# Node features, score weights and logits beside the edge-list work of the set-up; table steps moved into the rounds; turns counted by product and shift

**Profile.** The page is one execution under the profiler, slowest core; times in us unless marked ns, Lnnn a source line. Parts: engine busy times, 40 slices in busy tenths (PEclk is TensorE's granted clock), DMA queues, the critical chain, the costliest instruction groups (busy, mean ns, idle before and its releaser), DMA issues. The chain is left out here.

```text
span 2889.0 us, 67437 instructions
## 1 busy us (share of the span) xinstructions
PE 2167.5 (75%) x14142; PEld 1645.9 (57%) x14143; DVE 1905.9 (66%) x7116; ACT 665.2 (23%) x1204; POOL 1725.0 (60%) x1777
## 2 busy tenths in 40 slices
PE   0298989888898889886699856666666666666658
PEld 0255555555555555555699745555555555555547
DVE  7577777777777777774566555655565655555655
ACT  0333333333333333331100112222221222222210
POOL 0377777777777777760001146777767777777622
PEclk6599999999999999996699755566665655565558
DMA  1244554545454545552100023333333333333320
GB/s 43 68 125 137 139 142 129 142 129 142 129 143 129 142 130 141 139 127 75 32 1 2 15 63 77 82 83 83 84 78 84 84 82 81 84 83 83 78 46 12
DMA packets 433015, 264.84 MB, mean 92 GB/s; under 512 B 342821, under 2 KB 384660, under 8 KB 432948
## 3 DMA queue, kind: packets, MB, share of 16 engines
q0 software_dynamic: 68544, 171.40, 22.5%
q1 hardware_dynamic: 294418, 50.75, 9.2%
q10 hardware_dynamic: 69986, 41.88, 4.9%
HBM read 227.37 MB, written 15.97 MB: 84 GB/s over the span
## 5 line engine op out<-in xcount | busy, mean ns | idle before, releaser
L940 POOL DMA_INDIRECT edges_rows<-table,edges_idx x888 | 880.7, 992 | 302.0 <-issue 217.0
L2182 POOL DMA_INDIRECT all_arena<-table_kv,edges_idx x810 | 780.6, 964 | 301.3 <-issue 226.6
L1118 PE MATMUL edges_radial_ps<-edges_rows,edges_into_w 128*128 x1776 | 461.8, 396 | 101.6 <-SPq L957 75.3
L2394 PE MATMUL edges_acc<-edges_values,edges_into 128*128 128x136 f32 x1848 | 467.6, 417 | 11.7 <-DMA edges_values<-in_edge_attr 10.4
L1027 DVE TENSOR_SCALAR edges_cell<-first_ramp,first_strip_key,first_key 128x400 bf16<-128x400 f16 x1184 | 456.2, 385 | 0.0
L1118 PEld LDWEIGHTS edges_radial_ps<-edges_rows,edges_into_w 128*128 128x128 f32 x1776 | 319.3, 190 | 229.3 <-issue 188.9
L2394 PEld LDWEIGHTS edges_acc<-edges_values,edges_into 128*128 128x128 f32 x1848 | 387.0, 296 | 38.9 <-DVE edges_values L2286 20.1
L2364 PE MATMUL edges_t_ps<-all_ident,edges_into 128*128 128x128 bf16 x930 | 144.7, 287 | 344.6 <-DVE edges_into L2259 338.1
L1026 DVE TENSOR_SCALAR edges_low<-first_places,first_src_low 128x128 bf16<-128x128 bf16 x1184 | 339.4, 287 | 0.0
L2364 PEld LDWEIGHTS edges_t_ps<-all_ident,edges_into 128*128 128x128 bf16 x930 | 71.3, 120 | 383.5 <-DVE edges_into L2259 366.1
L1032 DVE TENSOR_SCALAR edges_into_w<-first_nodes,first_dst_f,first_weight 128x128 f32<-128x128 f32 x888 | 283.7, 373 | 0.0
(11 more groups left out here) (392 smaller groups left out, 2493.7 us busy)
## 6 DMA issues: line engine op xcount, KB each, us to landing
edges_values<-in_edge_attr SPq DMA_DIRECT2D x924, 32.0 KB
all_arena<-all_arena ACTq DMA_DIRECT2D x50, 400.0 KB
edges_rows<-table,edges_idx POOLq DMA_INDIRECT x888, 2.9
all_arena<-in_edge_attr ACTq DMA_DIRECT2D x51, 256.0 KB, 3.8
all_arena<-table_kv,edges_idx POOLq DMA_INDIRECT x810
edges_bias<-bias_kept SPq DMA_DIRECT2D x308, 12.0 KB
bias_kept<-edges_bias_out ACTq DMA_DIRECT2D x52, 64.0 KB
radial<-edges_radial_out ACTq DMA_DIRECT2D x25, 130.0 KB, 2.1
```

What stands on the lines that cost most here:

```text
L940: pool.indirect_dma_start(rows[:, n, :], None, table0, bass.IndirectOffsetOnAxis(ap=idx[:, n:n + 1], axis=0)).then_inc(s_rows[g], 16)
L1118: last = nc.tensor.matmul(radial_ps[:, 0:ROW0], into_w[:, h, j, :], rows[:, bass.ds(slot + h * G + j, 1), :].squeeze(1), start=False, stop ...
L2182: pool.indirect_dma_start(rows[:, n, :], None, table_kv, bass.IndirectOffsetOnAxis(ap=idx[:, n:n + 1], axis=0)).then_inc(s_rows[g], 16)
L2394: last = nc.tensor.matmul(acc[:, 0:2 * F + H2], into[:, g, j, :], values[:, h, j, :], start=False, stop=True, skip_group_check=True)
```

**Starting point.**

| what | before |
| --- | --- |
| time, median of 3 runs | 2891.59 us (2887.0 to 2894.93) |
| profiled execution, its own time | 2890.82 us |
| its span in the trace | 2889.0 us |
| mean granted TensorE clock | 0.788 of full speed |
| busy PE, DVE, ACT, POOL | 2167.5, 1905.9, 665.2, 1725.0 us |

**Task.**

```python
def L0(x, edge_index, edge_vec, edge_len, w_proj, radial_score, tangential_score, radial_distance_scale, w_out):
    sender, receiver = (edge_index[0], edge_index[1])
    proj = jnp.einsum('nf,hfg->nhg', x, w_proj)
    delta = proj[sender] - proj[receiver]
    radial_logits = jnp.einsum('ehf,hf->eh', delta, radial_score) - radial_distance_scale * edge_len[:, None]
    tangential_logits = jnp.einsum('ehf,hf->eh', delta, tangential_score)
    # softmax of each kind of logits over the edges of a receiver, weighted sum of delta, both added
    ...
    return x + out.mean(axis=1) @ w_out

x = layernorm(x + L0(x, ...))   # 4 heads, softmax over neighbours
x = layernorm(x + L1(x, ...))   # three rounds of mean over neighbours, linear, norm
x = layernorm(x + L2(x, ...))   # 8 heads of attention with an edge bias
x = layernorm(x + L3(x, ...))   # sums of x[src] + x[dst] + edge_attr
```

**Modification.** The edge-list block also loads w_proj, the scores, the distance scale and x, turns x on TensorE in groups of four windows that ScalarE copies out, forms u on VectorE, and multiplies all 25 windows by u into one bank; ScalarE copies the logits out. `node_linear` and the block ahead of it are gone here. The 38 steps that make `runs` stand in the block of the rounds, behind VectorE's wait for the weights, from a kept copy of the two window rows. The number of turns of a half window, before a comparison with 135 multiples of 6 and a sum over them, is now a product with 10923 and a shift by 16 bits.

```diff
 THIRD, THIRD_BIT = 683, 11
+SIXTH, SIXTH_BIT = 10923, 16
+assert all(t * SIXTH >> SIXTH_BIT == t // TURN for t in range(TILES + TURN)) and (TILES + TURN) * SIXTH < 1 << 24
...
+        win_kept = sb("win_kept", [P, 2, NW])
...
-                win = ph.sb("win", [P, 8, NW])
-                win_i = ph.sb("win_i", [P, 3, NW], I32)
-                ends_g = ph.sb("ends_g", [P, 2, NW])
-                ends_i = ph.sb("ends_i", [P, 2, NW], I32)
-                before_g = ph.sb("before_g", [P, NW])
-                again_g = ph.sb("again_g", [P, 2, NW])
-                fresh = ph.sb("fresh", [P, 4, NW])
-                run_f = ph.sb("run_f", [P, 6, NW + 2])
-                run_i = ph.sb("run_i", [P, 6, NW + 2], I32)
+                w_proj = ph.sb("w_proj", [F, H0, F])
+                score = ph.sb("score", [F, 2, H0 * F])
+                prod = ph.sb("prod", [F, H0, F])
+                u = ph.sb("u", [F, A0])
+                neg_c = ph.sb("neg_c", [P, 1])
+                logits = ph.sb("logits", [P, NW, A0])
+                x_t = ph.sb("x_t", [F, NW, P])
...
-                    sixes_i = pt.sb("sixes_i", [P, MOST_TURNS], I32)
-                    sixes = pt.sb("sixes", [P, MOST_TURNS])
-                    above = pt.sb("above", [P, NW, MOST_TURNS])
...
+                    x_ps = pt.ps("x_ps", [P, BANK])
+                    logit_ps = pt.ps("logit_ps", [P, BANK])
+                    s_w, s_x, s_u, s_x_ps, s_x_t, s_logits = (
+                        pt.sem(n) for n in ("s_weights", "s_nodes", "s_score_weights", "s_nodes_turned_ps", "s_nodes_turned",
+                                            "s_logits"))
+                    x_groups = [range(w, min(w + 4, NW)) for w in range(0, NW, 4)]
...
+                            sp.dma_start(w_proj[:, :, :], a["L0_gnn_w_proj"].rearrange("h f g -> f h g")).then_inc(s_w, 16)
+                            for n, name in enumerate(("L0_gnn_radial_score", "L0_gnn_tangential_score")):
+                                sp.dma_start(score[:, n], a[name].rearrange("h f -> (h f)").partition_broadcast(F)).then_inc(s_w, 16)
+                            sp.dma_start(neg_c[:, :], a["L0_gnn_radial_distance_scale"].partition_broadcast(P)).then_inc(s_w, 16)
+                            with nc.allow_non_contiguous_dma("rows"):
+                                sp.dma_start(x_in[:, 0:FULLW, :], by_node(a["x"][0:FULLW * P])).then_inc(s_x, 16)
+                                sp.dma_start(x_in[0:RESTW, FULLW, :], a["x"][FULLW * P:N]).then_inc(s_x, 16)
...
+                            sp.wait_ge(s_w, 64)
+                            sp.wait_ge(s_x, 32)
...
-                            step(pool.iota(sixes_i[:, :], [[TURN, MOST_TURNS]], base=0, channel_multiplier=0))
-                            step(pool.tensor_copy(sixes[:, :], sixes_i[:, :]))
...
                             dve.wait_ge(s_copied, 3)
+                            dve.wait_ge(s_w, 64)
+                            for n in range(2):
+                                step(dve.tensor_tensor(prod[:, :, :], w_proj[:, :, :], score[:, n].rearrange("p (h f) -> p h f", f=F), ALU.mult))
+                                step(dve.tensor_reduce(u[:, n * H0:(n + 1) * H0], prod[:, :, :], AX, ALU.add))
+                            dve.sem_inc(s_u, 1)
+                            step(dve.tensor_scalar(neg_c[:, :], neg_c[:, :], -1.0, None, ALU.mult))
+                            step(dve.tensor_scalar(lens[:, :], lens[:, :], neg_c[:, 0:1], None, ALU.mult))
...
-                            step(dve.tensor_tensor(above[:, :, :], over(win[:, 3, :], MOST_TURNS),
-                                                   sixes[:, :].unsqueeze(1).broadcast_to([P, NW, MOST_TURNS]), ALU.is_gt))
-                            step(dve.tensor_reduce(win[:, 4, :], above[:, :, :], AX, ALU.add))
+                            step(dve.tensor_scalar(win[:, 4, :], win[:, 3, :], 0.0, float(TURN - 1), ALU.max, ALU.add))
+                            step(dve.tensor_scalar(win[:, 4, :], win[:, 4, :], float(SIXTH), None, ALU.mult))
+                            step(dve.tensor_copy(win_i[:, 0, :], win[:, 4, :]))
+                            step(dve.tensor_scalar(win_i[:, 0, :], win_i[:, 0, :], SIXTH_BIT, None, ALU.logical_shift_right))
+                            step(dve.tensor_copy(win[:, 4, :], win_i[:, 0, :]))
...
+                            step(dve.tensor_copy(win_kept[:, :, :], win[:, 0:2, :]))
...
+                            pe.wait_ge(s_x, 32)
+                            for g, ws in enumerate(x_groups):
+                                if g:
+                                    pe.wait_ge(s_x_t, g)
+                                for k, w in enumerate(ws):
+                                    last = nc.tensor.transpose(x_ps[0:F, k * P:(k + 1) * P], x_in[:, w, :], ident[:, :])
+                                last.then_inc(s_x_ps, 1)
+                            pe.wait_ge(s_u, 1)
+                            pe.wait_ge(s_x_t, len(x_groups))
+                            for w in range(NW):
+                                last = nc.tensor.matmul(logit_ps[:, w * A0:(w + 1) * A0], x_t[:, w, :], u[:, :], start=True, stop=True)
+                            last.then_inc(s_logits, 1)
...
+                            for g, ws in enumerate(x_groups):
+                                act.wait_ge(s_x_ps, g + 1)
+                                act.copy(x_t[:, ws[0]:ws[0] + len(ws), :],
+                                         x_ps[0:F, 0:len(ws) * P].rearrange("p (w n) -> p w n", n=P)).then_inc(s_x_t, 1)
+                            act.wait_ge(s_logits, 1)
+                            act.copy(logits[:, :, :], logit_ps[:, 0:NW * A0].rearrange("p (w h) -> p w h", h=A0))
+
...
-                    @block.sync
-                    def _(sp):
-                        sp.dma_start(w_proj[:, :, :], a["L0_gnn_w_proj"].rearrange("h f g -> f h g")).then_inc(s_ld, 16)
-                        for n, name in enumerate(("L0_gnn_radial_score", "L0_gnn_tangential_score")):
-                            sp.dma_start(score[:, n], a[name].rearrange("h f -> (h f)").partition_broadcast(F)).then_inc(s_ld, 16)
-                        sp.dma_start(neg_c[:, :], a["L0_gnn_radial_distance_scale"].partition_broadcast(P)).then_inc(s_ld, 16)
-                        with nc.allow_non_contiguous_dma("rows"):
-                            sp.dma_start(x_in[:, 0:FULLW, :], by_node(a["x"][0:FULLW * P])).then_inc(s_ld, 16)
-                            sp.dma_start(x_in[0:RESTW, FULLW, :], a["x"][FULLW * P:N]).then_inc(s_ld, 16)
-                        sp.wait_ge(s_ld, 96)
...
-                    def _(dve):
-                        step = Chain(dve, s_ch)
-                        step(dve.tensor_copy(ends_g[:, 0, :], win[:, 0, :]))
-                        step(dve.scalar_tensor_tensor(ends_g[:, 1, :], win[:, 1, :], -1.0, win[:, 0, :], ALU.add, ALU.add))
-                        step(dve.tensor_scalar(ends_g[:, :, :], ends_g[:, :, :], float(THIRD), None, ALU.mult))
...
-                        step(dve.tensor_tensor(runs[0:1, :, :], run_i[0:1, 0:3, :], run_i[0:1, 3:6, :], ALU.bitwise_or))
-                        dve.wait_ge(s_ld, 96)
-                        for n in range(2):
-                            step(dve.tensor_tensor(prod[:, :, :], w_proj[:, :, :], score[:, n].rearrange("p (h f) -> p h f", f=F), ALU.mult))
-                            step(dve.tensor_reduce(u[:, n * H0:(n + 1) * H0], prod[:, :, :], AX, ALU.add))
-                        step(dve.tensor_scalar(neg_c[:, :], neg_c[:, :], -1.0, None, ALU.mult))
-                        step(dve.tensor_scalar(lens[:, :], lens[:, :], neg_c[:, 0:1], None, ALU.mult))
-
-                node_linear(nc, lambda nc, tag: Borrowed(nc, tag, flat, ph.at), "l0", x_in, u[:, :], F, A0, None, logits)
...
+                steps_at = Borrowed(nc, "table_steps", flat, near.at)
+                ends_g = steps_at.sb("ends_g", [P, 2, NW])
+                ends_i = steps_at.sb("ends_i", [P, 2, NW], I32)
+                before_g = steps_at.sb("before_g", [P, NW])
+                again_g = steps_at.sb("again_g", [P, 2, NW])
+                fresh = steps_at.sb("fresh", [P, 4, NW])
+                run_f = steps_at.sb("run_f", [P, 6, NW + 2])
+                run_i = steps_at.sb("run_i", [P, 6, NW + 2], I32)
...
                         dve.tensor_scalar(w_sq[:, 0, :], w_sq[:, 0, :], float(DK) ** -0.5, None, ALU.mult).then_inc(s_init, 1)
 
+                        step(dve.tensor_copy(ends_g[:, 0, :], win_kept[:, 0, :]))
+                        step(dve.scalar_tensor_tensor(ends_g[:, 1, :], win_kept[:, 1, :], -1.0, win_kept[:, 0, :], ALU.add, ALU.add))
+                        step(dve.tensor_scalar(ends_g[:, :, :], ends_g[:, :, :], float(THIRD), None, ALU.mult))
+                        step(dve.tensor_copy(ends_i[:, :, :], ends_g[:, :, :]))
...
+                        step(dve.tensor_tensor(runs[0:1, :, :], run_i[0:1, 0:3, :], run_i[0:1, 3:6, :], ALU.bitwise_or))
```

(78 more changed lines are left out.)

**Effect.** Faster: a run takes 1.2% less time than it did.

| what | before | changed |
| --- | --- | --- |
| time, median | 2889.3 us (4 runs) | 2854.84 us (4 runs, 2848.25 to 2857.09) |
| ratio | 1 | 0.9884, 95% interval 0.9872 to 0.9896 |
| span of the trace | 2889.0 us | 2855.3 us |
| mean granted clock | 0.788 | 0.789 |

The changed kernel is 34.5 us faster. (The 35 steps that make `runs` are called 38 ahead of the prediction; 35 is their number.)

What follows compares the result with a forecast made beforehand. The prediction took the serial set-up's longest chain, VectorE's and then the node product's, as the bound. From 2891.6 us it subtracted 39.4 us of set-up for 2852.2, taken as 2852 us, range 2844 to 2862.

Steps and rivals of the forecast that it cites:

- VectorE's chain sets the length of the set-up: Set-up, edge-list block: VectorE's work there ends at 56.0 us and the next block starts near 57.0, 39.4 us saved.
- two passes over 128x3375 elements give way to five short steps: Edge-list block on VectorE: 7.42 us of passes leave; five short steps and one copy cost about 1.3 us.
- the product of the nodes hides behind the edge lists: Set-up on TensorE and ScalarE: the old 24.4 us product, begun at about 34.4 us, would end near 58.8; earlier turns hide it.
- the 35 table steps: Moved from set-up to rounds: 7.5 us on VectorE, against 6.48 us idle there; its first reductions slip about 1.1 us.
- The slack of 4.3 us: Rounds: time before TensorE turns the result of VectorE's first reductions at 1442.53 us, said to absorb their 1.1 us slip.
- a microsecond off the set-up is a microsecond off the time: Whole kernel: set-up is serial, so what leaves its longest chain leaves the time, 39.4 us in all.
- a lower clock or a worse phase of the gathers: Rival, long edge stages after the shifted start: they give 39 us back, 2892 us; chance of same time 0.03.

**Why the prediction was right, and what it left out.**

The time went down because the set-up, which runs before anything else can, became 40.0 us shorter: its last block starts at 56.4 us where it started at 96.4, and the first gather at 81.6 where it was at 121.7. At the end 34.5 us of this were seen in one comparison (2889.3 to 2854.84) and 39.3 in another (2890.39 to 2851.11). The forecast was 39.4 us and 2852 us. That the first time is so near it is in part luck: the forecast starts from 2891.6 us, and with the 2889.3 us measured beside the changed kernel it would have been 2849.9, 4.9 us too low; the second comparison gives 2851.0 by the same sum, and 2851.11 was measured.

Point by point:

- That VectorE's chain sets the length of the set-up once the product runs beside it: right. The logits were copied out at 44.8 us, and VectorE worked on until 55.3. The forecast had 56.0 there. Most of the difference is that two steps over 128x812 elements, which took 1.12 and 0.94 us beside GpSimd's reduction before, took 0.58 us each; the reduction now runs beside the products for u.
- That two passes over 128x3375 elements give way to five short steps, 7.4 us less about 1.1: right. Put alone into the kernel before, this took 6.4 us off the set-up and 6.0 us off the time (ratio 0.9981, 0.9972 to 0.9991). The steps on 128x25 elements are 0.18 us each and one on 128x200 is 0.26 to 0.37, so most of a short step does not depend on its size. The Trainium skill, "VectorE: DVE Perf Modes", section on the TRN2 errata, states that VectorE's operations on SBUF sources pay a fixed cost per instruction; the rows agree in kind.
- That the product of the nodes hides behind the edge lists and is the largest term: right in the set-up. With the product back in series the set-up's last block started 23.8 us later. But the time rose by only 13.8 to 17.5 us.
- That the 35 table steps (short steps of VectorE that make the tables for a later edge stage), 7.5 us in the set-up, cost nothing once they stand in the rounds of the second layer: not quite. The slack of 4.3 us was read from the wrong consumer, TensorE's turn of the sums. VectorE's first reductions do not only feed TensorE's turn, they also free the bank that the ninth window needs, and that need comes earlier. In one trace of the changed kernel the weights landed late, the steps ended at 1407.3 us, and TensorE waited 1.31 us there; in the second trace the steps ended at 1399.9 and it did not wait. What the move is worth at the end stays below what the runs resolve: with the steps put back alone the set-up was 7.6 us longer and the kernel took 2854.38 us.
- That a microsecond off the set-up is a microsecond off the time: this step failed, and the range of 2844 to 2862 us covered it; the forecast had named a lower clock or a worse phase of the gathers as worth "a few us either way". A pause put into the changed kernel's set-up, 7.8 us by the start of its last block, left the time at 2850.62 us (2851.11 without it, run beside it); one of 24.4 us cost 16.1; one of 41.4 us cost 24.9 to 28.6, by which of the two times of the changed kernel it is set against. In the kernel before, 41.2 us cost 33.3 (ratio 1.0125, 1.0108 to 1.0141). In the changed kernel most is lost at the earliest start: from the pause of 8 us to that of 24, 16.6 us in the set-up were 16.6 us of time, and from there to that of 41, over two comparisons, 16.6 us were 12.5. The place is mainly the first edge stage, first gather to last radial matmul: 1187.4 and 1181.4 us in two traces of the changed kernel, 1173.9 to 1179.6 in the nine traces that start later.

Part of that stage's length is TensorE's clock. In the changed kernel's first trace the granted clock, given as a share of full speed, falls three times in the middle of the stage and once near its end. One of them, TensorE's timeline:

```profile
537.97 1.58 PE L1089 MATMUL edges_radial_ps<-edges_rows,edges_into_w 128*128 x6 [0.20 <-issue]
539.65 0.85 PE L1084 MATMUL edges_cells_ps<-edges_cell,edges_low 128*128 128x400 bf16 x4
542.10 2.56 PE L1089 MATMUL edges_radial_ps<-edges_rows,edges_into_w 128*128 x6 [1.60 <-SPq L928]
544.45 1.77 PE L1042 MATMUL edges_hidden_ps<-edges_attr_t,edges_w 128*128 128x512 f32 x2
546.06 0.97 PE L1049 MATMUL edges_attr_ps<-edges_w,edges_hidden 128*128 128x32 f32 x8
```

and the same trace in windows of 2 us (busy times of PE, PEld, DVE, ACT and POOL, then the granted clock, DMA share and GB/s):

```profile
538.00:540.00 2.00, 1.90 (x8) 1.24 (x9) 2.00 (x9) 0.00 (x0) 1.70 (x2) 1.00 0.43 123
540.00:542.00 2.00, 0.50 (x3) 0.10 (x1) 1.48 (x7) 0.00 (x0) 1.39 (x3) 1.00 0.29 79
542.00:544.00 2.00, 1.90 (x5) 1.52 (x6) 0.00 (x0) 0.00 (x0) 1.46 (x2) 0.64 0.43 121
544.00:546.00 2.00, 2.00 (x4) 1.01 (x3) 0.29 (x1) 1.13 (x1) 1.62 (x2) 0.51 0.41 98
546.00:548.00 2.00, 2.00 (x16) 1.50 (x15) 1.40 (x7) 1.97 (x3) 1.39 (x3) 1.00 0.33 102
```

TensorE waits 1.60 us for gathered rows (the wait is released by the queue that counts landed gathers), the granted clock then falls from 1.00 to about 0.5, which is 1.2 GHz of 2.4, and six matmuls that took 1.58 us take 2.56. It is back at 1.00 by 546 us. Summed over windows of 5 us from 28 us after the first gather, the loss (window times one less clock) is 6.8 us in that trace, 3.4 in the changed kernel's second one and 1.8 in the kernel before. A later start does not do away with it: it is 0 in both kernels with the pause of 41 us, with the table steps put back and with the 200 bytes allocated alone, 1.7 with the pauses of 8 and 24 us, and 3.4 or 3.5 with the product in series and with the turns alone changed. The Trainium skill, "TensorE: Matmul & The Clock Gate", part 1, says that the clock gate is set by how busy the engine has been of late and that activity releases it; the return under load agrees. A wait of this length alone does not bring a fall: that trace has 35 waits of 1.2 us or more for gathered rows in the same part of the stage, and the clock fell behind four of them. What sets these four apart was not tested.

So the clock accounts for about 5 us (6.8 less 1.8) of the 7.8 that the first edge stage was longer in that trace than before. The rest is TensorE standing idle: from 28 us after the first gather until 12 us before the last radial matmul it was idle for 130.5 and 129.1 us in the changed kernel's two traces, for 126.8 before, and for 124.0 to 127.2 in all nine that start later. Waits of 1.2 us or more for gathered rows numbered 35 and 32 there, and 25 to 28 in the nine. Why the earliest start is followed by more such waits was not found. A move of the buffers by 200 bytes is excluded as a cause (allocating that room alone gave ratio 1.0, 0.999 to 1.001), and whether TensorE idles or works in the set-up makes no more than a few us: 24 us of pause and 24 us of product gave 2867.24 and 2868.64. Open as well is why the changed kernel, its start put back to that of before by the pause of 41 us, is 8 to 9 us faster than before (ratio 0.9968, 0.9957 to 0.998); in its one trace 8.6 us of this lie in the attention's edge stage, 1070.2 us against 1078.8. The set-up's 40.0 us are measured; that the end shows 34 to 39 of them is measured; what takes the rest is only partly found.

**What to carry to other kernels.**

Where blocks with barriers stand one behind the other ahead of the main loop, list each engine's chain in them: work of idle engines (here loads, turns and a small product) fits beside the longest chain, and the new length is that chain's. Before work is moved into an engine's idle time elsewhere, find every consumer of what it does next, buffers that it frees included, and take the earliest. And do not count a saving ahead of a long pipelined stage to the microsecond: a pause of the same length put in is a cheap test of what such a microsecond is worth, and here it was nothing for the first 8 us of pause and the full length for the next 17; in the kernel before, 41 us of pause were worth 0.8 of their length.

**What was not expected of the hardware.**

A pause ahead of the long stages did not add its length: with 41 us of it the kernel before took 33.3 us more, the changed one 24.9 to 28.6. In a stage that otherwise ran at a granted clock of 1.00, a wait of TensorE of 1.6 us was followed by about 3.5 us at half of it, while most waits as long (31 of 35 in that trace) were followed by none.
